# Zero padding moved from queries to keys in the cross-attention scores, with two loads moved

## The diff under test

The zeros that keep the two heads of a pair apart stand in `ks` (two copies, each with one half zero) instead of `qs`. A plain matmul takes 128 queries of both heads against 512 columns of keys; a transposed one takes one head's 51 rows. The layout of the exps, the clears and the value copy's engine (VectorE to ScalarE) change with it. On SyncE's queue the load of the second cross tile comes two steps after the first, and that of the third behind the last store.

```diff
-        prob2 = arena[:, 0:4 * 4 * D].rearrange("p (n c h q) -> p n c h q", n=4, h=2, c=DC)
+        prob2 = arena[:, 0:4 * 4 * D].rearrange("p (n h c q) -> p n h c q", n=4, h=2, c=DC)
-        qs = [mid(f"qs{p}", [P, 2, NB * NPAIR, D], BF16) for p in range(3)]
-        ks = [mid(f"ks{p}", [P, NB * NPAIR, D], BF16) for p in range(3)]
+        qs = [mid(f"qs{p}", [P, NB * NPAIR, D], BF16) for p in range(3)]
+        ks = [mid(f"ks{p}", [P, 2, NB * NPAIR, D], BF16) for p in range(3)]
...
-                load_parts(sp, (ks[p], ks[p]), c_parts, t, s_ks[p])
-                load_parts(sp, (qs[p][:, 0], qs[p][:, 1]), x_parts, t, s_qs[p])
+                load_parts(sp, (ks[p][:, 0], ks[p][:, 1]), c_parts, t, s_ks[p])
+                load_parts(sp, (qs[p], qs[p]), x_parts, t, s_qs[p])
...
-            sp.wait_ge(s_zero, 9)
+            sp.wait_ge(s_zero, 15)
+            load2(0, 0)
             for p in range(2):
-                load2(p, p)
                 step(T - 4 + p, p, True)
-            load2(2, 2)
+            load2(1, 1)
             for p in range(2):
                 step(T - 2 + p, p, False)
+            load2(2, 2)
...
             for p in range(3):
-                pool.memset(ks[p][:, :, :], 1.0).then_inc(s_zero, 1)
+                for r in range(2):
+                    pool.memset(ks[p][HALF * r:HALF * (r + 1), r], 1.0).then_inc(s_zero, 1)
+                    pool.memset(ks[p][HALF * (1 - r):HALF * (2 - r), r], 0.0).then_inc(s_zero, 1)
+                pool.wait_ge(s_zero, 5 * p + 4)
                 pool.memset(vs[p][:, :, :, HD:VW], 1.0).then_inc(s_zero, 1)
-                pool.memset(qs[p][:, :, :, :], 0.0).then_inc(s_zero, 1)
+                pool.wait_ge(s_zero, 5 * p + 5)
...
-            def head_scores(u, t, b, h, p):
-                pe.wait_ge(s_mx, H * u + h + 1)
-                r, j = h % 2, b * NPAIR + h // 2
-                for c in range(DC):
-                    mm = pe.matmul(sS[h % 2][:, c * D:(c + 1) * D], qs[p][:, r, j, c * P:(c + 1) * P], ks[p][:, j, :],
-                                   start=True, stop=True)
-                mm.then_inc(s_sc, 1)
+            def pair_scores(u, t, b, n, p):
+                pe.wait_ge(s_mx, H * u + n + 1)
+                c, j = n % DC, b * NPAIR + n // DC
+                pe.matmul(sS[c][:, :], qs[p][:, j, c * P:(c + 1) * P], ks[p][:, :, j, :], start=True, stop=True).then_inc(s_sc, 1)
...
                 for c in range(DC):
-                    mm = pe.matmul(sT[k % 2][:, c * 2 * D:(c + 1) * 2 * D], ks[p][:, j, c * P:(c + 1) * P], qs[p][:, :, j, :],
-                                   start=True, stop=True)
+                    for r in range(2):
+                        at, rows = (r * DC + c) * D, slice(HALF * r, HALF * r + KM)
+                        mm = pe.matmul(sT[k % 2][:, at:at + D], ks[p][rows, r, j, c * P:(c + 1) * P], qs[p][rows, j, :],
+                                       start=True, stop=True)
                 mm.then_inc(s_tp, 1)
...
-                                   prob2[:, h // 2, c, h % 2, :], start=(c == 0), stop=(c == DC - 1))
+                                   prob2[:, h // 2, h % 2, c, :], start=(c == 0), stop=(c == DC - 1))
...
+            def copy_values(t, p):
+                act.wait_ge(s_v2p, t + 1)
+                act.copy(vs[p][:, :, :, 0:HD], b7[:, 0:D].rearrange("p (c n d) -> p c n d", c=DC, d=HD)).then_inc(s_v2, 1)
...
                     exps(u, 3)
+                    if left and b == 0:
+                        copy_values(t + 1, (p + 1) % 3)
                     act.wait_ge(s_pg, 2 * u + 4)
...
-                dve.tensor_reduce(nmax2[b][:, :, h % 2, h // 2], sS[h % 2][:, :].rearrange("p (c f) -> p c f", c=DC), AX.X,
+                dve.tensor_reduce(nmax2[b][:, h % DC, :, h // DC], sS[h % DC][:, :].rearrange("p (r f) -> p r f", r=2), AX.X,
                                   ALU.max, negate=True).then_inc(s_mx, 1)
```

More of the change, by code:

```diff
@@ L512, in place_rows @@
                 for r in range(2):
-                    sp.dma_start(qs[p][HALF * r + KS:HALF * r + KM, r, b * NPAIR:(b + 1) * NPAIR, :],
+                    sp.dma_start(qs[p][HALF * r + KS:HALF * r + KM, b * NPAIR:(b + 1) * NPAIR, :],
                                  nrow2[n * r:n * (r + 1), :]).then_inc(s_nr, 16)
@@ L920, in ahead @@
                             for h in heads:
-                                head_scores(u + 2, t + 1, b, h, p1)
+                                pair_scores(u + 2, t + 1, b, h, p1)
                     pair_scores_T(u, b, 1, p)
@@ L958, in step2 @@
                         for h in range(2):
-                            head_scores(u + 3, t + 1 + b, 1 - b, h, p2 if b else p1)
+                            pair_scores(u + 3, t + 1 + b, 1 - b, h, p2 if b else p1)
                     turn_sums(u, b)
             def first_scores(n):
-                head_scores(n // H, 0, n // H, n % H, 0)
+                pair_scores(n // H, 0, n // H, n % H, 0)
             turn_max(T - 1)
@@ L996, in _ @@
                 if 20 <= n < 22:
-                    head_scores(2, 1, 0, n - 20, 1)
+                    pair_scores(2, 1, 0, n - 20, 1)
             pe.wait_ge(s_w2a, len(TURNED))
@@ L1275, in exps @@
                 act.wait_ge(s_pg, 2 * u + k // 2 + 1)
-                act.activation(prob2[:, k, :, :, :].rearrange("p c h q -> p (c h q)"), sT[k % 2][:, :], ACT.Exp,
+                act.activation(prob2[:, k, :, :, :].rearrange("p h c q -> p (h c q)"), sT[k % 2][:, :], ACT.Exp,
                                scale=SCALE).then_inc(s_ex, 1)
@@ L1302, in _ @@
                     rows(0)
+                if n == 17:
+                    copy_values(0, 0)
             exps(0, 0)
@@ L1478, in head_max @@
                     dve.wait_ge(s_n2, 4 * u - 4)
-                dve.tensor_reduce(nmax2[b][:, :, h % 2, h // 2], sS[h % 2][:, :].rearrange("p (c f) -> p c f", c=DC), AX.X,
+                dve.tensor_reduce(nmax2[b][:, h % DC, :, h // DC], sS[h % DC][:, :].rearrange("p (r f) -> p r f", r=2), AX.X,
                                   ALU.max, negate=True).then_inc(s_mx, 1)
-            def copy_values(t, p):
-                dve.wait_ge(s_v2p, t + 1)
-                dve.tensor_copy(vs[p][:, :, :, 0:HD], b7[:, 0:D].rearrange("p (c n d) -> p c n d", c=DC, d=HD)).then_inc(s_v2, 1)
             def normalise(u, t, b):
@@ L1529, in step2 @@
                             head_max(u + 2, b, h)
-                            if h == 5 and b == 0:
-                                copy_values(t + 1, (p + 1) % 3)
                     if left > b:
@@ L1548, in _ @@
                 head_max(n // H, n // H, n % H)
-                if n == 13:
-                    copy_values(0, 0)
             for h in range(2):
```

## The computation

```python
# q = x1, k = v = ctx: (32, 64, 256); 8 heads of 8 rows each
qh = q.reshape(B, 8, 8, 256); kh = k.reshape(B, 8, 8, 256); vh = v.reshape(B, 8, 8, 256)
qk = einsum('bhdq,bhdl->bhql', qh, kh) * 8 ** -0.5
ret = einsum('bhql,bhdl->bhdq', softmax(qk, axis=-1), vh)     # then gamma * ret
```

## The kernel as it stood

| what | value |
|---|---|
| median of three runs | 890.82 us |
| profiled execution | 890.36 us, span 888.3 us, mean granted clock 0.987 |
| busy share of the span: TensorE, VectorE, ScalarE, GpSimd | 95%, 55%, 43%, 30% |
| 200 to 380 us: plain scores (L832), 400 matmuls | 60.9 us busy |
| 200 to 380 us: transposed scores (L863), 205 matmuls | 58.6 us busy |
| 200 to 380 us: weighing (L875), 800 matmuls | 61.3 us busy |
| 200 to 380 us: VectorE's maxima (L1479), 201 | 129.1 us busy, 34.2 us idle before them |
| 200 to 380 us: ScalarE's exps (L1276), 101 | 100.0 us busy, mean 1014 ns |
| ScalarE's wait ahead of an exp for L863, at 260.15 and 267.18 us | 0.29 and 0.21 us |
| VectorE's copy of the values (L1484), 13 | mean 415 ns |
| GpSimd's clears at the start: `ks` (2048 bf16), `qs` (4096 bf16) | 1.80 and 3.51 us each |
| GpSimd idle at 33.89 us, after its first split | 6.70 us |

### One profiled run, no edit

The page is one execution under the profiler, slowest core; times in us unless marked ns, Lnnn a source line. Parts: engine busy times, 40 slices in busy tenths (PEclk is TensorE's granted clock), DMA queues, the critical chain, the costliest instruction groups (busy, mean ns, idle before and its releaser), DMA issues.

```text
span 888.3 us, 18400 instructions
## 1 busy us (share of the span) xinstructions
PE 842.9 (95%) x5206; PEld 558.1 (63%) x5207; DVE 492.2 (55%) x1262; ACT 378.5 (43%) x761; POOL 268.7 (30%) x491
## 2 busy tenths in 40 slices
PE   4999999979999999999899999999999999999995
PEld 2677666654444444444677777777777777777664
DVE  2566666666888888886785333333333333257663
ACT  1333333346666666667324223333333333322221
POOL 9334333320111111111327776000000000277771
PEclk9999999979999999999999999999999999999998
DMA  8665667942243231420002223133333333233331
GB/s 209 134 168 147 157 170 160 239 98 50 56 91 80 65 96 49 97 50 4 1 1 101 101 97 110 60 99 107 103 107 105 106 106 106 78 98 106 102 110 36
DMA packets 94482, 88.00 MB, mean 99 GB/s; under 512 B 12700, under 2 KB 83052, under 8 KB 94444
## 3 DMA queue, kind: packets, MB, share of 16 engines
q1 hardware_dynamic: 67648, 51.26, 23.6%
q10 hardware_dynamic: 20460, 18.95, 7.3%
q0 software_dynamic: 6336, 17.31, 6.1%
HBM read 51.04 MB, written 36.04 MB: 98 GB/s over the span
## 4 chain that ended last, share of the span: by engine, by line
PE 79%; POOL 6%; DVE 4%; issue 4%; ACT 3%; DMA 2%; SPq 1%; POOLq 0%; DVEq 0%; ACTq 0%
PE bank L1117 11%; PE bank L1040 10%; PE bank L1132 8%; PE bank L875 8%; PE bank L863 7%; PE bank L832 6%; POOL back L667 4%; PE bank L1057 4%; PE bank L715 3%; PE bank L762 2%; PE bank L1111 2%; PE bank L1124 2%; ACT arena L1276 2%; PE bank L1059 2%; PE bank L885 2%
## 5 line engine op out<-in xcount | busy, mean ns | idle before, releaser
L1479 DVE TENSOR_REDUCE nmax<-bank 128x2 f32<-128x512 f32 x256 | 164.8, 685 | 42.6 <-PE bank L832 40.4
L1040 PE MATMUL bank<-w13T,aT_all 128*128 128x352 f32 x448 | 151.3, 460 | 0.0
L667 POOL DMA_INDIRECT back<-y_rows,slot_i x66 | 66.9, 1014 | 222.0 <-DMA y_rows<-yg 203.2
L1276 ACT ACTIVATE arena<-bank 128x1024 f32<-128x1024 f32 x128 | 126.7, 1015 | 8.7 <-PE bank L863 8.6
L1117 PE MATMUL bank<-w13T,xgT 128*128 x324 | 109.5, 460 | 0.1
L1318 ACT ACTIVATE dsilu<-bank 128x176 f32<-128x176 f32 x112 | 35.6, 318 | 145.5 <-PE bank L1040 145.4
L1040 PEld LDWEIGHTS bank<-w13T,aT_all 128*128 128x128 f32 x448 | 79.3, 190 | 26.3
L832 PE MATMUL bank<-ks,qs 128*128 128x256 bf16 x512 | 80.7, 278 | 5.5 <-DVE nmax L1479 5.5
L1132 PE MATMUL bank<-w2T,hidT 128*128 x324 | 83.3, 380 | 0.9 <-ACT hidT L1357 0.6
L875 PE MATMUL bank<-arena,vs 128*32 128x256 f32 x1024 | 77.9, 389 | 0.2
L1753 DVE TENSOR_TENSOR hid<-bank,silu 128x176 f32<-128x176 f32 x81 | 27.7, 342 | 90.4 <-ACT silu L1353 90.4
(11 more groups left out here) (182 smaller groups left out, 1267.5 us busy)
## 6 DMA issues: line engine op xcount, KB each, us to landing
xg<-spare SPq DMA_DIRECT2D x81, 128.0 KB, 2.3
y_rows<-yg ACTq DMA_DIRECT2D x81, 128.0 KB, 2.3
spare<-w2T SPq DMA_DIRECT2D x64, 128.0 KB, 2.3
qs<-spare SPq DMA_DIRECT2D x32, 256.0 KB, 4.2
spare<-w2T SPq DMA_DIRECT2D x64, 96.0 KB, 3.9
ks<-spare SPq DMA_DIRECT2D x32, 192.0 KB, 3.3
aT_all<-in_L_ffn_w ACTq DMA_DIRECT2D x16, 352.0 KB
w2T<-in_ctx SPq DMA_DIRECT2D x32, 64.0 KB, 3.3
```

The costliest lines, as they stand in the source:

```text
L667: pool.indirect_dma_start(out=back[t % 3][:, k, :], out_offset=None, in_=y_rows[:, :], in_offset=bass.IndirectOffsetOnAxis(ap=slot_i[:, n: ...
L1040: mm = pe.matmul(bUp[n % 3], aT_all[:, t, c, :], w13T[:, 2 * m + h, c, :], start=(c == 0), stop=(c == DC - 1))
L1276: act.activation(prob2[:, k, :, :, :].rearrange("p c h q -> p (c h q)"), sT[k % 2][:, :], ACT.Exp, scale=SCALE).then_inc(s_ex, 1)
L1479: dve.tensor_reduce(nmax2[b][:, :, h % 2, h // 2], sS[h % 2][:, :].rearrange("p (c f) -> p c f", c=DC), AX.X, ALU.max, negate=True).then_i ...
```

## On the chip

Faster: a run takes 0.56% less time than it did.

Eight executions of the changed kernel have a median of 883.59 us (881.59 to 890.11), beside 889.06 us for eight of the kernel before (887.92 to 891.48). The ratio is 0.9944, with a 95% interval of 0.9916 to 0.9972. In a later comparison nine executions have a median of 883.46 us beside 889.86 us for 22 of before: 0.9922, interval 0.9899 to 0.9945. The change saves 5 to 7 us.

The account below looks back on a forecast made before the run. In cross-attention it took TensorE, with almost no idle time, and ScalarE's ring of 7.10 us per batch row as close together. 890.8 - 7 (ring) - 4 (loads) = 880 us; range 870 to 888.

Parts of the forecast that it names:

- clears: GpSimd's clears grow by some 6 us, about its 6.70 us of slack; cost nothing to 0.5 us.
- value copy: In cross-attention, it goes into ScalarE's 1.9 us wait, for nothing; in the slower case it lengthens the ring by 0.41 us.
- ScalarE's ring in the cross stage: ScalarE's chain from one copy of the weighted sums to the next, 7.10 us per batch row; about 7 us saved.
- the order of the loads: Cross-stage loads moved on SyncE's queue, so the last self-attention stores wait less; estimated 4 us saved.
- the transposed scores overlap: In cross-attention, half-height pieces overlap in pairs: a pair's 0.44 us issue falls to 0.22 to 0.30.
- the wait ahead of the second exp: ScalarE's 0.21 to 0.29 us wait in the cross-stage ring, all it gains: about 0.23 x 32 = 7 us.
- plain scores: In cross-attention, two matmuls of 512 columns replace four of 256, streaming the same columns; next to nothing expected.
- the third wait of the last self-attention stores: Stores waiting behind the third cross-stage load; it mostly goes as that load moves behind the last store, the first stays.

## Looking back

### Why the prediction was right about the direction and the main cause, and wrong about the loads

The forecast was 880 us (870 to 888): 7 us from ScalarE's ring in the cross stage, 4 us from the order of the loads. The changed kernel took 883.59 us (889.06 before), and in a later comparison 883.46 (889.86 before). The miss of some 3.5 us is about the loads' term.

**Main cause, as forecast: the transposed scores overlap.** A pair's transposed scores were two matmuls over 128 rows and 512 columns, 0.60 us; they are now four over 51 rows and 256 columns, on alternating halves of the array, and take 0.39 us. The prediction read this overlap from half-height matmuls of the self-attention stage, and it held here: the first two of the four take 0.28 us together, and 0.39 us at full height. With the same four matmuls at full height, and all the rest of the change in place, the kernel took 889.25 us, 0.9998 of the kernel before (0.9976 to 1.0019). So the whole measured gain, 5 to 7 us, needs the half height. Whether half height alone, with the zeros left in the queries, gives all of it was not run. The Trainium skill, in "TensorEngine Tiling (Array Packing)", section "Theoretical Speedup", gives up to 2x for a contraction of at most 64 rows; the trace agrees as far as it goes: 0.61 us at full height became 0.39 us, each with the drain of its last matmul, and per exp TensorE was busy 0.36 us where it had been 0.57.

**Size right by luck, place wrong: what the ring takes of it.** TensorE saves 0.2 us per pair, four times in a batch row, but ScalarE's ring from copy to copy is a chain of its own, and the prediction let it keep only the wait ahead of the second exp, 0.21 to 0.29 us: 7 us over 32 batch rows. Measured were 6.5 us over 29 rings. Yet that wait is still 0.21 and 0.29 us in the trace after. The gain is spread: the first exp starts 0.48 us after the copy and not 0.58, since its scores are there sooner (the matmuls end at 262.36 us, the exp starts at 262.59), which moves the second exp forward by as much and leaves its recorded wait; and the way from the second exp to the next copy shortens by 0.12 to 0.21 us (5.20 us before from 260.15 to 265.35, 4.99 and 5.07 after). So the forecast's 7 us came from a wait that did not shrink, and its nearness to the measured 6.5 is luck. A wait in the trace shows where the lateness surfaces, not how much of it is there to win.

**Right: plain scores, value copy and clears cost and gain next to nothing.** Half as many plain matmuls with twice the columns took 0.60 us where 0.61 had been. The value copy took 0.35 us inside ScalarE's wait ahead of the sums' copy: 0.35 + 1.61 = 1.96 us, the wait of before. The clears ended 7 us later, against 6.70 us of idle time: the first norm came 0.48 us late, the second did not.

**The step that failed: 4 us from the loads.** The prediction said that the third wait of the last self-attention stores "mostly goes", as the third load went behind the last store. The measured gain is nothing: with the three loads put back in their old places the changed kernel took 883.20 us, beside 883.46 us. In the old order a load stood ahead of the stores of tiles 12, 13 and 14 (the last is 15); in the new order, ahead of those of tiles 12 and 14. It was the middle place that came free. The place ahead of tile 14's stores, on which GpSimd's last split waits, was taken by the second load in place of the third, and that wait stayed: 8.21 to 9.44 us in three traces with the new order (the changed kernel twice, and the one with full-height matmuls), 8.61 and 8.94 us in two with the old. The freed place did win something (the split of tile 14 started at 166.07 to 166.87 us and not at 168.60 and 169.16), but most of that was lost in the last wait: the split behind it came at 180.61 to 182.10 us with the new order, at 182.04 and 182.26 with the old. That a load holds up the stores was right: with that load, too, moved behind the last store, the wait fell to 3.43 us and the median of the kernel to 878.64 us, 4.8 us less, of which the trace shows 2.3 by the end of the cross stage. The reading went wrong at asking which load had moved, where the question was which place in the queue had come free. The Trainium skill, in "DMA: Bandwidth & Descriptors", section "Queues, rings and completion order", says that each DMA engine consumes a queue's descriptors in ring order; the trace agrees in so far as GpSimd waited 6 us longer for the stores behind the load than without it, but it does not tell the order apart from the bandwidth that the load takes.

### What to carry to other kernels

Where a contraction has at most 64 rows, give its pieces their own halves of the array instead of padding one operand with zeros: the padded form paid the full time. Before counting such a saving, find the ring that sets the period; here TensorE saved about 0.8 us per batch row in the transposed scores, and the period fell by 0.22 in the mean. When transfers in one queue are reordered, write down the old and the new queue in full, and look at what stands just ahead of the transfer that ends last.

### What the runs showed of the hardware that was not expected

Executions of the changed kernel scatter by 8.5 us in one comparison and by 4.7 in the other. In the one profiled at 886.32 us, 4.7 us above the one profiled at 881.59, some 3 us of it come from TensorE's granted clock behind the cross stage. There the clock was 0.83 from 415 to 435 us, that is, partly at 1.2 GHz and partly at 2.4, where a quicker execution had 1.00. In both, TensorE had idled just before, in the same places (0.34 us and 1.00 us). Timelines of TensorE, the execution with the dip first:

```profile
420.12 0.44 PE L910 MATMUL bank<-ident,x_all 128*128 128x128 f32 x2 [1.00 <-DVE x_all L1518]
...
422.32 2.38 PE L1043 MATMUL bank<-w13T,aT_all 128*128 128x352 f32 x4
...
435.08 1.03 PE L1060 MATMUL bank<-w2T,dhidT 128*128 128x256 f32 x4
```

```profile
419.97 0.44 PE L910 MATMUL bank<-ident,x_all 128*128 128x128 f32 x2 [1.00 <-DVE x_all L1518]
...
422.17 1.43 PE L1043 MATMUL bank<-w13T,aT_all 128*128 128x352 f32 x4
...
431.79 1.03 PE L1060 MATMUL bank<-w2T,dhidT 128*128 128x256 f32 x4
```

The same four matmuls of L1043 took 2.38 and 1.43 us, and a stretch that began 0.15 us late ended 3.29 us late. The Trainium skill, in "TensorE: Matmul & The Clock Gate", section "Part 1: The HAM clock gate", says that the point at which the clock changes varies from run to run of the same kernel. These two traces agree, and go further: here the clock fell in one execution and stayed in the other. Whether the new kernel falls into this dip more often than the old one was not tried: executions of the kernel before at a clock of 0.982 and 896.14 us occurred as well.
